# Nine full one-hot tables and two partial ones in a DLRM tower kernel

**Profile.** One profiled execution on the slowest core, in us unless ns is written; L12 is line 12 of the kernel. 1 busy time (PEld: TensorE's weight loads), 2 busy tenths in 40 slices (PEclk: granted clock), 3 DMA queues, 4 the chain that ended last, 5 costly groups with the idle time before them and its releaser, 6 DMA issues.

```text
span 106.2 us, 3580 instructions
## 1 busy us (share of the span) xinstructions
PE 100.9 (95%) x1537; PEld 81.3 (77%) x1537; DVE 63.9 (60%) x196; ACT 58.5 (55%) x86; POOL 64.5 (61%) x71
## 2 busy tenths in 40 slices
PE   4999999999999999999999699999999999999992
PEld 4996557756686888686867589889889889996990
DVE  4098999999999999999970062117211541056111
ACT  4066598999999999999906221012811156102120
POOL 2777777777777777777777777777777730000000
DMA  1599999476773899722212121222212210000000
GB/s 27 162 391 351 399 388 366 104 280 168 203 275 63 323 330 231 216 49 62 49 49 56 49 56 49 56 69 54 60 51 56 56 49 0 6 6 6 0 0 1
DMA packets 6350, 13.73 MB, mean 129 GB/s; under 512 B 1886, under 2 KB 3038, under 8 KB 6334
## 3 DMA queue, kind: packets, MB, share of 16 engines
q1 hardware_dynamic: 4286, 9.30, 25.9%
q0 software_dynamic: 2048, 4.20, 14.9%
HBM read 13.49 MB, written 0.00 MB: 127 GB/s over the span
## 4 chain that ended last, share of the span: by engine, by line
PE 93%; issue 2%; DVE 2%; POOL 1%; ACT 0%; POOLq 0%
PE work_ps L262 23%; PE work_ps L263 20%; PE gram_ps L291 12%; PE work_ps L327 10%; PE work_ps L340 7%; PE rows_ps L275 7%; PE work_ps L353 6%; PE work_ps L318 4%; PE work_ps L302 2%; PE work_ps L347 2%; DVE gram L521 1%; DVE pairs L531 1%; PE rows_ps L242 0%; DVE h L550 0%; POOL ident L224 0%
## 5 line engine op out<-in xcount | busy, mean ns | idle before, releaser
L231 POOL DMA_INDIRECT rows<-tbl,ids_sb x64 | 63.7, 996 | 20.7 <-issue 19.2
L511 DVE TENSOR_SCALAR hot<-hot_ids_sb,row_no 128x512 fp32r<-128x512 int16 x73 | 36.2, 499 | 3.0 <-DMA hot_ids_sb<-hot_ids 3.0
L262 PE MATMUL work_ps<-hot,table_hi 128*128 128x512 f32 x73 | 31.9, 436 | 0.0
L263 PE MATMUL work_ps<-hot,table_lo 128*128 128x512 f32 x73 | 28.8, 394 | 0.0
L501 DVE TENSOR_TENSOR table_lo<-table,table_hi 128x128 fp32r<-128x128 f32 (+1 forms) x83 | 23.2, 289 | 0.4 <-ACT table_hi L402 0.4
L262 PEld LDWEIGHTS work_ps<-hot,table_hi 128*128 128x128 f32 x73 | 13.7, 187 | 10.5 <-DVE hot L511 7.8
L402 ACT CAST table_hi<-table 128x1280 fp32r<-128x1280 f32 (+2 forms) x11 | 11.7, 1064 | 6.5 <-DMA table<-tbl 6.5
L263 PEld LDWEIGHTS work_ps<-hot,table_lo 128*128 128x128 f32 x73 | 13.8, 189 | 1.4
L543 DVE TENSOR_SCALAR h<-work_ps,b_sb 128x128 f32<-128x128 f32 x8 | 2.8, 351 | 19.8 <-PE work_ps L327 19.8
L291 PE MATMUL gram_ps<-feat 128*32 128x26 f32 x1024 | 12.9, 194 | 1.5 <-issue 1.0
L443 ACT COPY feat<-rows_ps 128x512 f32<-128x512 f32 x16 | 10.9, 716 | 6.0 <-PE rows_ps L275 6.0
(11 more groups left out here) (35 smaller groups left out, 77.0 us busy)
## 6 DMA issues: line engine op xcount, KB each, us to landing
table<-tbl SPq DMA_DIRECT2D x5, 640.0 KB, 4.3
table<-tbl SPq DMA_DIRECT2D x4, 512.0 KB, 8.7
rows<-tbl,ids_sb POOLq DMA_INDIRECT x64, 3.4
hot_ids_sb<-hot_ids SPq DMA_DIRECT2D x1, 768.0 KB, 10.8
w1p<-w_pairs SPq DMA_DIRECT2D x1, 702.0 KB
table<-tbl SPq DMA_DIRECT2D x2, 256.0 KB, 4.6
w1d<-w_dense SPq DMA_DIRECT2D x1, 512.0 KB
w_sb<-w SPq DMA_DIRECT2D x1, 512.0 KB, 8.8
```

Source lines behind the costliest of these rows:

```text
L231: nc.gpsimd.indirect_dma_start(rows[:, t, c - GATHER0, :], None, tables[f - 1], bass.IndirectOffsetOnAxis(ap=ids_sb[:, t, f - 1:f], axis=0 ...
L262: nc.tensor.matmul(hot_ps[:, q % 4, :], table_hi[:, q % HI_RING, k, :], moving, start=k == 0, stop=False)
L263: nc.tensor.matmul(hot_ps[:, q % 4, :], table_lo[:, q % LO_RING, k, :], moving, start=False, stop=k == chunks(q) - 1).then_inc(hot_used, 1)
L511: nc.vector.tensor_scalar(hot[:, n % HOT_RING, :], hot_ids_sb[:, q, :], row_no[:, counts.index(chunks(q)), k:k + 1], None, ALU.is_equal).t ...
```

**Starting point.**

| what | value |
|---|---|
| median time of 3 runs | 108.54 us (108.33 to 108.56) |
| the profiled execution: time, span | 108.05 us, 106.2 us |
| granted TensorE clock | 1.00 |
| busy TensorE, VectorE, ScalarE, GpSimd | 100.9, 63.9, 58.5, 64.5 us |
| TensorE in the chain that ended last | 93% of the span |
| TensorE weight loads waiting for VectorE's one-hots | 7.8 us, 26 times |
| one-hot products, by their places in the chain | 7.31 to 55.87 us |
| Gram products of tile 0 begin | 56.40 us |
| four row transposes in the chain | 0.44 us |
| two products of the first dense layer in the chain | 0.42 us |
| pairs of tile 0 turned; copied, until the first layer begins | 0.59 us; 0.76 us |
| last gather issued | 84.92 us, one every 1.25 us before |

**Task.**

```python
e = jnp.stack([tbl_0[ids[:, 0]], ..., tbl_25[ids[:, 25]]], axis=1)      # 512 x 26 x 128
combined = jnp.concatenate([dense[:, None, :], e], axis=1)              # 512 x 27 x 128
inter = jnp.einsum('bfd,bgd->bfg', combined, combined)
iu0, iu1 = np.triu_indices(27, k=1)
z = jnp.concatenate([dense, inter[:, iu0, iu1]], axis=1)
h = jnp.concatenate([z, dense], axis=1)
h = jnp.maximum(h @ W_top1 + b_top1, 0.0)       # 512
h = jnp.maximum(h @ W_top2 + b_top2, 0.0)       # 256
y = h @ W_top3
```

**Change tried.** Table 6 no longer is a full one-hot table: its products cover samples 128 to 511 alone, and the rows of tile 0 are gathered. Table 7, gathered before, is now a one-hot table for samples 256 to 511, and the rows of tiles 0 and 1 are gathered. The gathers are 63 now: 17 in tile 0, 16 in tile 1, 15 in tiles 2 and 3. The 20 products of table 6 stand in two halves around the second half of the Gram products of tile 0; those of table 7 stand in tile 1, with their matrices made by VectorE alone, there. The 17 products of the identity are gone. Row groups are turned in other places. The first table is loaded by ScalarE's queue, in parts of 2 and 6 chunks instead of 4 and 4 by SyncE's; the ids come in four loads instead of three, and the dense rows behind table 2. In the packing of tile 0 the second copy is ScalarE's.

```diff
-ONE_HOT = [5, 8, 11, 18, 24, 0, 2, 3, 4, 6]
-GATHERED = [n for n in range(TABLES) if n not in ONE_HOT]
+ONE_HOT = [5, 8, 11, 18, 24, 0, 2, 3, 4]
+LATE = [(6, BATCH // 4), (7, BATCH // 2)]
+HOT = ONE_HOT + [n for n, _ in LATE]
+GATHERED = [n for n in range(TABLES) if n not in HOT] + [n for n, _ in reversed(LATE)]
...
-ACT_CHUNKS = [1, 1, 2, 1, 2, 2, 2, 2, 2, 2]
-ID_BATCHES = [(0, 1), (1, 4), (4, len(ONE_HOT))]
+ACT_CHUNKS = [1, 1, 2, 1, 2, 2, 2, 2, 2, 2, 0]
+ID_BATCHES = [(0, 1), (1, 2), (2, 4), (4, len(HOT))]
+FIRST_PART = 2
 
...
-FIRST_FILL = [[], [], [], [], [(0, 0)], [(0, 1), (0, 2)], [(0, 3)], [(1, 0)], [(1, 1)], [(1, 2)]]
-MID_FILL = [(1, 3)]
-FILL = [([(2, 0)], [], []), ([(2, 1), (2, 2)], [(2, 3)], []), ([(3, 0), (3, 1)], [(3, 2), (3, 3)], []), ([], [], [])]
-WARM_UP, WARM_PACK, WARM_PAIRS = 28, 10, 7
+def late_class(n):
+    return FEATURES - 1 - n
+def gathered_of(t, g):
+    ends = {late_class(n): end for n, (_, end) in enumerate(LATE)}
+    return [c for c in GROUPS[g] if t * P < ends.get(c, BATCH)]
+ROW_GROUPS = [(t, g) for t in range(TILES) for g in range(NG) if gathered_of(t, g)]
+def groups_through(t):
+    return sum(u <= t for u, _ in ROW_GROUPS)
+FIRST_FILL = [[], [], [], [], [(0, 0), (0, 1)], [], [(0, 2), (0, 3)], [(0, 4)], [(1, 0)]]
+MID_FILL = [(1, 1)]
+FILL = [([(1, 2), (1, 3)], [(2, 0)], []), ([(2, 1), (2, 2)], [(2, 3)], []), ([(3, 0), (3, 1)], [(3, 2)], [(3, 3)]), ([], [], [])]
+WARM_UP = 28
+LATE_SPLIT = 5
...
-        NQ = len(ONE_HOT)
+        NQ, NT = len(ONE_HOT), len(HOT)
...
+        packed_first, packed_second = sem("packed_first"), sem("packed_second")
...
+        def late_kept(n):
+            return 2 + (NQ + 1) // 2 + 1 + n
...
+        def samples(q):
+            return slice(0 if q < NQ else LATE[q - NQ][1], BATCH)
+        def bank(q):
+            return q % 4 if q < NQ else 3
...
-            return [(n, n + 1) for n in range(dve_chunks(q))] + [(dve_chunks(q), chunks(q))]
+            rest = [(dve_chunks(q), chunks(q))] if ACT_CHUNKS[q] else []
+            return [(n, n + 1) for n in range(dve_chunks(q))] + rest
...
+        def take_rect(copy, n):
+            first, step, cols = RECTS[n]
+            at = sum(HALF * c for _, _, c in RECTS[:n])
+            g = gram[:, :, :]
+            src = bass.AP(g.tensor, g.offset + first, [list(g.ap[0]), [step, HALF], [1, cols]])
+            return copy(pairs[:, at:at + HALF * cols].rearrange("p (r k) -> p r k", r=HALF), src)
+        def first_parts():
+            return [(0, FIRST_PART), (FIRST_PART, chunks(0))]
...
-            def load_table(q, parts=1):
-                rows_of = tables[ONE_HOT[q]].rearrange("(p k) d -> p k d", p=CHUNK)
+            def load_table(q):
+                sp.dma_start(table[:, q % TABLE_RING, 0:chunks(q), :], rows_of(q)).then_inc(table_in[q], 16)
 
             load_hot_ids(sp, 0)
-            load_table(0, parts=2)
             load_hot_ids(sp, 1)
             load_table(1)
+            load_hot_ids(sp, 2)
+            load_table(2)
             sp.dma_start(dense_sb[:, :, :], dense.rearrange("(t p) d -> p t d", p=P)).then_inc(dense_in, 16)
-            load_table(2)
-            load_hot_ids(sp, 2)
+            load_hot_ids(sp, 3)
             load_table(3)
-            for q in range(TABLE_RING, NQ):
+            for q in range(TABLE_RING, NT):
                 sp.wait_ge(lo_ready, pieces_before(q - TABLE_RING + 1))
                 load_table(q)
...
-                    for c in GROUPS[g]:
+                    for c in gathered_of(t, g):
...
-            def hot_products(q):
-                if q >= 4 and q % 2 == 0:
+            def hot_products(q, first=0, end=None):
+                if 4 <= q < NQ and q % 2 == 0:
                     pe.wait_ge(hot_feat_ready, 1 + (q - 2) // 2)
-                for k in range(chunks(q)):
+                if q >= NQ and first == 0:
+                    pe.wait_ge(hot_feat_ready, 5 if q == NQ else late_kept(q - NQ - 1))
+                for k in range(first, chunks(q) if end is None else end):
                     if k < dve_chunks(q):
 
...
-                        moving = hot[:, at % HOT_RING, :]
+                        moving = hot[:, at % HOT_RING, samples(q)]
...
+                        moving = act_hot[:, at % ACT_RING, samples(q)]
+                    rows_t = hot_ps[:, bank(q), samples(q)]
+                    nc.tensor.matmul(rows_t, table_hi[:, q % HI_RING, k, :], moving, start=k == 0, stop=False)
+                    nc.tensor.matmul(rows_t, table_lo[:, q % LO_RING, k, :], moving,
                                      start=False, stop=k == chunks(q) - 1).then_inc(hot_used, 1)
...
-                    if t == 1:
-                        pe.wait_ge(hot_feat_ready, 2 + (NQ + 1) // 2)
+                    if 1 <= t <= len(LATE):
+                        pe.wait_ge(hot_feat_ready, late_kept(t - 1))
...
                 for n in range(PAIR_TILES):
+                    if n <= 1:
+                        pe.wait_ge(packed_second if n else packed_first, t + 1)
...
+                    pe.wait_ge(hot_feat_ready, late_kept(1))
...
             for q in range(NQ):
                 hot_products(q)
-                if q == 1:
+                if q == 2:
                     turn_dense()
                 turn_rows(FIRST_FILL[q])
 
             gram_products(0, *GRAM_BLOCKS[0])
             turn_rows(MID_FILL)
+            hot_products(NQ, 0, LATE_SPLIT)
             gram_products(0, *GRAM_BLOCKS[1])
             turn_rows(FILL[0][0])
+            hot_products(NQ, LATE_SPLIT)
             layer1_dense(0, 0)
             layer1_dense(0, 1)
-            keep_warm(WARM_PACK)
             turn_pairs(0)
-            keep_warm(WARM_PAIRS)
             turn_rows(FILL[0][1])
             for t in range(1, TILES):
                 layer1(t - 1, 0, with_dense=t > 1)
+                turn_rows(FILL[t - 1][2])
                 layer1(t - 1, 1, with_dense=t > 1)
-                turn_rows(FILL[t - 1][2])
                 gram_products(t, *GRAM_BLOCKS[0])
                 layer1(t - 1, 2)
                 layer1(t - 1, 3)
+                if t == 1:
+                    hot_products(NQ + 1)
                 gram_products(t, *GRAM_BLOCKS[1])
                 layer2(t - 1)
                 turn_rows(FILL[t][0])
...
+            def keep_late(n):
+                q = NQ + n
+                act.wait_ge(hot_used, chunks_before(q + 1))
+                nc.scalar.copy(feat[:, samples(q), late_class(n)], hot_ps[:, bank(q), samples(q)]
+                               ).then_inc(hot_feat_ready, 1)
...
-            split_hi(0, 0, 2)
-            split_hi(0, 1, 2)
+            first_in = [table_in[0], first_table_rest_in]
+            for (first, end), loaded in zip(first_parts(), first_in):
+                act.dma_start(table[:, 0, first:end, :], rows_of(0)[:, first:end, :]).then_inc(loaded, 16)
+            for (first, end), loaded in zip(first_parts(), first_in):
+                split_hi(0, first, end, loaded)
             make_hot(0)
-            split_hi(1)
+            split_hi(1, 0, chunks(1), table_in[1])
...
                 if q + 1 < NQ:
                     make_hot(q + 1)
-                if q + 2 < NQ:
-                    split_hi(q + 2)
-                if q == 1:
+                    split_hi(q + 2, 0, chunks(q + 2), table_in[q + 2])
+                if q == 2:
                     keep_dense()
                 if q % 2 == 1 or q == NQ - 1:
                     keep_classes(q)
                 keep_rows(FIRST_FILL[q])
+            make_hot(NQ)
+            split_hi(NQ + 1, 0, chunks(NQ + 1), table_in[NQ + 1])
             keep_rows(MID_FILL)
             keep_rows(FILL[0][0])
+            act.wait_ge(gram_ready, 1)
+            take_rect(nc.scalar.copy, 1).then_inc(packed_second, 1)
+            keep_late(0)
             keep_rows(FILL[0][1])
             for t in range(1, TILES):
                 relu1_even(t - 1, 0)
                 keep_rows(FILL[t - 1][2])
                 relu1_even(t - 1, 2)
+                if t == 1:
+                    keep_late(1)
                 relu2_even(t - 1)
                 keep_rows(FILL[t][0])
...
-                    nc.vector.tensor_scalar(hot[:, n % HOT_RING, :], hot_ids_sb[:, q, :],
+                    nc.vector.tensor_scalar(hot[:, n % HOT_RING, samples(q)], hot_ids_sb[:, q, samples(q)],
...
+                take_rect(nc.vector.tensor_copy, 0).then_inc(packed_first, 1)
+                if t >= 1:
+                    take_rect(nc.vector.tensor_copy, 1).then_inc(packed_second, 1)
...
-                for m in range(1, H1C, 2):
+            def relu1_odd(t, parts=range(1, H1C, 2)):
+                for m in parts:
...
-            for q in range(1, NQ):
-                for piece in range(len(pieces(q))):
+            def make_pieces(q, first=0, end=None):
+                for piece in range(first, len(pieces(q)) if end is None else end):
                     split_lo(q, piece)
```

(75 more changed lines are left out.)

**Predicted.** The prediction took VectorE to set the one-hot stage and TensorE the rest; -6.1 + 1.75 + 0.9 + 2.3 made about -1.1 us, so 107.4 us, range 106.4 to 108.8 us.

**Effect.** The change made the kernel slower: 110.2 us median of 4 runs (108.84 to 110.61) beside 108.44 us of the kernel before. The profiled execution took 110.45 us, its span is 108.7 us against 106.2, and the mean granted TensorE clock is 0.984 instead of 1.00.

A forecast was written before the change was run, and what follows sets the result against it.

The forecast's parts named there:

- The step that failed: Tile 0, Gram products up to the packing: starts earlier, and half of the first late table adds 1.75 us before their end.
- The 6.1 us: One-hot stage on VectorE: time taken from the path by nine full tables instead of ten and the earlier first load.
- the removed table: One-hot stage: a ten-chunk table costs VectorE 8 x 0.66 + 0.41 = 5.7 us, so Gram products of tile 0 begin that much earlier.
- the first table's earlier load: Start of the one-hot stage: removes the 0.42 us for which VectorE waited for the first table's second half.
- ten late products: TensorE, before the end of the Gram products of tile 0: half of the first late table adds 1.75 us.
- 0.9 for the packing: Packing of tile 0 on TensorE: takes 4.15 us where it lasted 3.28, so 0.9 us more.
- The packing's sum: Packing of tile 0: transposes 0.9, ten products 1.75, two dense products and turning 0.75, copy 0.75, together 4.15 us.
- 2.3 us were to be added: Tile 1 on TensorE: the second late table's 20 products of 256 columns add 2.3 us.
- The rival that was named: Late products on TensorE: 40 at 0.19 us cost 7.6 us instead of 5.8, giving 109.2 us; chance of slower 0.15.

**Why the prediction was wrong.**

The prediction was a gain of 1.1 us, to 107.4 us; the kernel lost 1.8 us by the medians (108.44 to 110.2).

**The main cause is the supply of TensorE's instructions.** They come in blocks of 256. With the change, the first half of the Gram products of tile 0, exactly 256 instructions that TensorE works off in under 2 us where none is missing, begins five instructions behind the border of a block. From that border to the arrival of the block after it took 4.8 us (50.2 to 55.0 us), so TensorE stood still for 2.42 us. The kernel before has the same kind of gap, but there the border falls into the middle of the Gram half, and slower work (row transposes) lay before the next one; it lost 0.97 us. This is shown by moving alone, with some of the warming products at the start exchanged for more and smaller ones: with 112 instructions added the changed kernel lost the gap and took 106.98 us; with 256 added, the gap was back at the same product (109.95 us); the old kernel moved by 192 got gaps of 1.49 and 1.16 us in tile 0 and took 111.71 us. With the layers' weights loaded early, so that their loads ended at 42.2 us, the changed kernel kept a gap of 2.27 us (110.47 us).

**The gap cost a second time by the clock.** Busy time of the engines in stretches, with the granted clock (the third figure from the end of each row, ahead of the DMA share and GB/s), first of the changed kernel, then of the one moved by 112:

```profile
52.60:55.00 2.40, 0.00 (x1) 0.00 (x0) 1.97 (x5) 2.34 (x4) 1.88 (x2) 1.00 0.20 55
55.00:59.00 4.00, 4.00 (x29) 3.52 (x32) 0.00 (x0) 0.93 (x2) 3.00 (x4) 0.61 0.21 53
```

```profile
52.60:55.00 2.40, 2.32 (x16) 2.24 (x16) 1.95 (x5) 2.34 (x4) 1.86 (x2) 1.00 0.18 55
55.00:59.00 4.00, 3.93 (x145) 3.60 (x144) 1.56 (x3) 2.16 (x5) 3.02 (x4) 1.00 0.20 53
```

In the changed kernel TensorE has no product that starts and ends between 52.6 and 55.0 us, and then runs mostly at the lower of its two levels, 1.2 GHz; a mean of 0.61 is a mix of the two. The ten products of 384 columns there take 0.32 us instead of 0.18, which is 1.4 us. Gap and clock together are 2.42 + 1.4 = 3.8 us, and the second layer of tile 0 begins 3.77 us later than in the kernel moved by 112 (74.54 and 70.77 us). Of the four runs of the changed kernel the one whose clock stayed at 1.00 took 108.84 us, the three at 0.984 took 109.95 to 110.61.

**The step that failed** is the treatment of the 5.1 us from the start of the Gram products of tile 0 to the packing of their results (56.40 to 61.53 us) as a fixed amount of work that only moves and takes the new products in. It held a gap of 0.97 us labelled "issue", which was carried along as if it were part of the work. The gap depends on what stands before it in the stream; it grew to 2.42 us, and the lower clock behind it was not in the sum either.

**The sum nearly came out once the gap was out of the way, but in part by luck.** Starts of the same steps, in us against the kernel before:

| step | predicted | moved by 112 | as changed |
|---|---|---|---|
| Gram products of tile 0 begin (before: 56.40) | -6.1 | -5.6 | -5.6 |
| first layer of tile 0 begins (64.81) | -3.45 | -3.7 | +0.1 |
| second layer of tile 0 begins (71.73) | -1.1 | -1.0 | +2.8 |
| last copy of the output (104.41) | -1.1 | -0.7 | +2.4 |

The 6.1 us were 5.7 for the removed table, by VectorE's rows, and 0.42 for the first table's earlier load. That VectorE sets the one-hot stage held, but both sizes were too large. The subtraction that ends the ninth table (the first of the two merged in each line), in the timeline of VectorE before and after:

```profile
48.76 0.62 DVE L501 TENSOR_TENSOR table_lo<-table,table_hi 128x256 fp32r<-128x256 f32 x2
```

```profile
48.48 0.61 DVE L570 TENSOR_TENSOR table_lo<-table,table_hi 128x256 fp32r<-128x256 f32 x2
```

The one that ends the tenth table stood at 54.08 us, so the removed table had taken 5.32 us and not 5.7: its rows lie 0.60 or 0.66 us apart (52.42, 53.02, 53.68), and the prediction took the longer pitch for all eight. The earlier load gave 0.28 us of its 0.42, since VectorE's first one-hot started at 5.73 us instead of 5.57.

From the Gram products to the first layer the prediction added 2.65 us (1.75 for ten late products, 0.9 for the packing). Moved by 112, this stretch takes 10.36 us (50.77 to 61.13) instead of 8.41; as 0.97 us of gap is gone from it, the added work is 2.9 us. (The packing's sum had 0.75 us for two dense products and the turning of the pairs, where the rows of the kernel before give 0.42 and 0.59; measured were 0.45 and 0.34.) From there to the second layer 2.3 us were to be added, and 2.7 were. So a first step 0.5 us short and work 0.7 us longer than forecast stood against a gap of 0.97 us that fell away. At the end, gaps of 0.30 and 0.48 us in tile 3, where the kernel before has one of 0.2, take some of the gain back.

**The rival that was named did not act.** It was that narrow products would cost no less than a weight load, 0.19 us. They cost what their columns say: 0.18 us for 384 and 0.12 us for 256, beside the 0.175 and 0.115 that were scaled from 0.23 us. The loss came from nothing that the prediction priced.

**What to carry to other kernels.**

A gap that the profile labels "issue" in a dense run of small products is no fixed cost: count TensorE's instructions, see whether such gaps agree modulo 256, and see which border lies before the run. A change that adds or removes instructions ahead of it moves every border behind it, so compare two versions with the gaps taken out, or move both by some instructions, before judging the change itself. Where work can be placed freely, put slow products (wide ones, or such that wait anyway) between two runs of small ones, so that a block lasts longer than its successor takes to come. Moved by 112 the changed kernel has this by chance: the ten products of 384 columns lie between two borders, 4.2 us apart by the same count, without a gap. No run placed products for this purpose.

**What the runs showed of the hardware.**

All 15 gaps of 0.2 us or more that the six traces put to "issue" on TensorE behind the one-hot stage stand at 195 or 196 modulo 256 of the instruction count. From the border before to the end of the gap it took 3.3 to 4.8 us in the two traces of before and after, while 250 instructions of Gram products are worked off in 1.8 us (125 products with their loads). The pages of both kernels count 12 packets of 0.20 MB in all on the instruction queue q8; with 256 more instructions the changed kernel has 13. That these packets are the blocks TensorE waits for is read from their times, size and number; no run changed the packets themselves.

The Trainium skill, "Runtime: NRT & Kernel Launch", section "Instruction fetch mechanics", says that an engine's instructions are refilled in blocks of 16 KiB, 256 instructions, with the next block fetched while the current one runs. The spacing of the gaps and the packets of 16,384 bytes agree. It also calls the cost of a border "mostly hidden"; here the measurement differs: 2.42 us at one border, and 3% of the time of the old kernel moved by 192. The Trainium skill, "Advanced Engine Details and Errata", section "ISA Cache", gives two cache lines of 256 instructions; that a gap stands at the end of the block during which the next packet was fetched fits it.

Two things stay open. In the changed kernel the packet started 2.3 us behind the border, in the kernel before 1.0 us. With the weights early it started 1.4 us behind it, but took 1.40 us instead of 0.92, and the gap was nearly as long (2.27 us); what delays the block is not known. And the clock fell behind gaps of 2.42 and 2.27 us but in the profiled runs not behind those of 1.73 and 1.49 us; no run tried what decides it.
